# The head of the expert stage made inside the last attention image, and probability transposes placed between the halves of the product with V

## The chip, the cores and the metric

The kernel runs on one core of a Trainium2 chip. The metric is the time of one execution on the device, in microseconds (us); the smaller the better. TensorE (PE) does matmuls and transposes, VectorE (DVE) and ScalarE (ACT) elementwise work, GpSimd (POOL) elementwise work and indirect DMAs, SyncE (SP) issues the plain DMAs.

## The reference

The input is 8 images of 512 channels on 32 x 32 points, so N = 1024 tokens of 512 numbers each. One layer of a metaformer is computed: attention, and then a mixture of experts, each with its residual.

```python
x = x + attention(_ln_c(x), Wq, bq, Wk, bk, Wv, bv, Wo, bo)   # 8 heads of 64
t = tokens(x)                                                 # (8, 1024, 512)
n = _ln_t(t)
affinity = softmax(n @ gate_weight).transpose(0, 2, 1)        # 16 experts
gating, index = top_k(affinity, 128)     # per image and expert
h = gelu(n[index] @ w1 + b1); y = h @ w2 + b2
t = t.at[index].add(gating * y) + ...    # scatter-add into t
```

Everything is float32. Products are made of split numbers: each operand is stored as a high part (rounded to fp32r) and a low part (what the rounding left), and three products of parts replace one.

## The kernel before

The program has two blocks, one after the other, with a barrier of all engines between them. Within a block each engine runs its own instruction list in order, and semaphores written by hand tie the lists together.

**The attention block** goes over the 8 images. For an image it makes 64 units (`UNITS`): unit s is 128 query rows of one head. PE writes the scores of unit s into `S` (L925), DVE takes the row maximum (L741), ACT takes the exponential into `prob` (L533). Two units later PE transposes `prob` in two halves of four 128x128 tiles through the two PSUM banks of `ring` (`turn_probs`, L936; each half waits until DVE has freed its bank), ACT copies the high part to `PT` (L542), DVE subtracts for the low part (L809), and PE multiplies with V in four parts of four matmuls, two parts in each unit (`product_with_v`, L978). For an even unit ACT's copy also waits for `pv_done`, the end of an earlier product that reads the same buffer. Four times an image, the projections of the next head pair stand between (L878).

After the units comes the wrap: the output projection (L1020), the residual and the statistics on DVE (L774, L666), the second normalisation (`inverse_root` L683 to L691, `normalise` L696), the transposes of the normalised tiles (L1076), their product with the gate, the softmax over experts, its transposes (L945) and the store of the affinities (L408). In images 1 to 7 the next image's tiles stand in between; in the last image (b = 7) there are none. `xt` (the image's tokens), `V` and `PT` (the transposed probabilities) are unused then.

The top 128 tokens of each expert are found by rounds of three DVE instructions on half rows (`pick_step`, L100 to L105). For images 0 to 3 these picks are done in the attention block, into `best_a` and `pos_a`.

**The expert block** visits each expert for two groups of four images (a visit v has an expert and a group of G = 4 gathered tiles of 128 tokens). Visits 0 and 1 are experts 0 and 1 on images 0 to 3, visits 2 and 3 the same on images 4 to 7; from expert 2 on the order is regular. At its start the block merges the two half lists of images 0 to 3 (`reverse_second_half`, two PE transposes in `turn_choice`, `join_halves`), which gives the row numbers `idx` and the weights `gates`; POOL then gathers four tiles (`early_gather(0)`, L1275), PE transposes them (`turn`, L1636), ACT and DVE split them (L1375, L1488), and PE runs the two matmul layers (`project_1` L1626, `project_2` L1655). Meanwhile SP loads the weights of expert 0 into `wraw`, and ACT and DVE or POOL split them into `ws` (L1397, L1579, L1326). The picks of images 4 to 7 run on DVE between its other work in visits 0 and 1; when they end, PE can go on to visit 2.

## Time and profile before

| what | value |
|---|---|
| median of 3 runs | 3168.74 us (3167.8 to 3183.52) |
| the profiled execution's own time | 3167.52 us |
| its span, first to last instruction | 3165.6 us |
| mean granted TensorE clock | 0.985 |
| PE busy, DVE busy, ACT busy, POOL busy | 97%, 72%, 58%, 35% |
| last image's last scores, last store of the attention block, first DVE instruction of the expert block | 2294.05, 2352.90, 2355.23 |

The span is what the trace covers; the time of a run is 1.9 us longer. All positions in the text are us from the span's start. A matmul that is called busy is one that is under way, its pipeline's tail included, so that a short stop of PE doesn't show in the busy share; the distance from one group's start to the next shows it.

### The profile page before, as it was taken

Reading aid. Unit: us, or ns where it says so; the run is one execution under the profiler, and the core shown is the slowest. Engines: PE = TensorE matmul, PEld = TensorE weight load, DVE = VectorE, ACT = ScalarE, POOL = GpSimd, SP = SyncE. Lnnn points to the kernel's source line nnn. Section 1 sums busy time; section 2 is a strip of 40 time slices with the busy share of each in tenths; the row PEclk is TensorE's granted clock in tenths of the full one; section 3 lists DMA queues with packets and bytes.
Section 4 is the critical chain, followed back from the end, with each engine's and each line's share of the span. In section 5 each row is a group of like instructions: output and inputs, shape, how many; then the busy total and the mean of one; then the engine's idle time right before and its main releaser. Section 6 shows DMA issues by size and latency. Waiting matters only on the chain. (4 is left out here: it accounts for less than half of the span.)

```text
span 3165.6 us, 49525 instructions
## 1 busy us (share of the span) xinstructions
PE 3065.2 (97%) x18052; PEld 2660.0 (84%) x18052; DVE 2276.1 (72%) x3550; ACT 1833.9 (58%) x3353; POOL 1111.7 (35%) x1123
## 2 busy tenths in 40 slices
PE   6999999999999999999999999999968999999998
PEld 5988889888888888898888888888966788888886
DVE  6878688678768876886787788878846655655653
ACT  4776678477747756784677477567834333333332
POOL 2225223412513251244125132512426444444443
PEclk9999999999999999999999999999978999999999
DMA  7123221321231232213211312312134566566564
GB/s 240 38 61 107 65 61 50 117 68 38 66 128 38 64 110 62 64 51 113 68 38 58 133 42 64 110 34 62 44 114 123 114 148 144 124 146 144 124 147 60
DMA packets 121620, 283.66 MB, mean 90 GB/s; under 512 B 22465, under 2 KB 30657, under 8 KB 110657
## 3 DMA queue, kind: packets, MB, share of 16 engines
q1 hardware_dynamic: 92736, 213.72, 20.8%
q0 software_dynamic: 28672, 67.13, 11.5%
q8 instruction: 133, 2.18, 0.3%
q14 instruction: 79, 0.64, 0.1%
HBM read 173.08 MB, written 74.15 MB: 78 GB/s over the span
## 5 line engine op out<-in xcount | busy, mean ns | idle before, releaser
L809 DVE TENSOR_TENSOR PT<-ring,PT 128x512 fp32r<-128x512 f32 x1024 | 662.3, 686 | 171.0 <-ACT PT L542 167.0
L542 ACT ACTIVATE PT<-ring 128x512 fp32r<-128x512 f32 x1024 | 562.5, 596 | 195.7 <-PE ring L936 184.8
L741 DVE TENSOR_REDUCE nmax<-S 128x1 f32<-128x1024 f32 x512 | 619.8, 1211 | 41.9 <-PE S L925 41.8
L925 PE MATMUL S<-kd,qs 128*128 128x512 f32 x2048 | 602.3, 416 | 9.6 <-ACT prob L533 8.0
L533 ACT ACTIVATE prob<-S,nmax 128x1024 f32<-128x1024 f32 x512 | 573.3, 1120 | 48.1 <-DVE nmax L741 48.1
L978 PEld LDWEIGHTS O<-PT,V 128*128 128x128 f32 x4096 | 550.2, 189 | 40.0
L978 PE MATMUL O<-PT,V 128*128 128x256 f32 x4096 | 570.8, 282 | 0.0
L936 PE MATMUL ring<-ident,prob 128*128 128x128 f32 x4096 | 547.1, 274 | 14.0 <-DVE PT L809 6.9
L471 POOL COPY oS<-oHL 64x256 f32<-64x256 f32 x256 | 100.4, 392 | 1283.1 <-ACT oHL L599 1278.6
L936 PEld LDWEIGHTS ring<-ident,prob 128*128 128x128 f32 x4096 | 458.7, 140 | 53.8 <-issue 44.6
L925 PEld LDWEIGHTS S<-kd,qs 128*128 128x128 f32 x2048 | 349.3, 191 | 60.5 <-ACT prob L533 13.8
L1655 PE MATMUL p<-ws,hT 128*128 128x512 f32 x1536 | 375.9, 397 | 2.4 <-POOL hT L1320 2.4
L1626 PE MATMUL p<-xT,ws 128*128 128x512 f32 x1536 | 357.2, 392 | 4.8 <-DVE xT L1488 3.0
L1626 PEld LDWEIGHTS p<-xT,ws 128*128 128x128 f32 x1536 | 290.5, 189 | 66.6 <-DVE ws L1483 2.3
L1655 PEld LDWEIGHTS p<-ws,hT 128*128 128x128 f32 x1536 | 281.3, 188 | 60.4 <-POOL hT L1320 2.7
L878 PE MATMUL ring<-nT,wqk 128*128 128x512 f32 x1152 | 267.5, 391 | 3.6 <-DVE PT L809 2.6
L1281 POOL DMA_INDIRECT out_dram<-y,idxc x112 | 178.9, 1597 | 229.8 <-ACT y L1401 196.9
L878 PEld LDWEIGHTS ring<-nT,wqk 128*128 128x128 f32 x1152 | 214.4, 188 | 51.3 <-issue 7.9
L1383 ACT ACTIVATE hf<-p,b1s 128x512 f32<-128x512 f32 x128 | 88.1, 688 | 235.8 <-PE p L1626 226.9
L473 POOL TENSOR_TENSOR oT<-oHL,oS 64x256 f32<-64x256 f32 x256 | 188.3, 735 | 20.5
L1020 PE MATMUL S<-wo,nT 128*128 128x512 f32 x768 | 191.3, 399 | 0.0
L878 PE MATMUL O<-PT,nT 128*128 128x512 f32 x768 | 185.1, 397 | 1.7 <-DVE prob L712 1.7
(135 smaller groups left out, 3434.5 us busy)
## 6 DMA issues: line engine op xcount, KB each, us to landing
kd<-kd SPq DMA_DIRECT2D x128, 256.0 KB, 3.7
wraw<-w_dram SPq DMA_DIRECT2D x32, 1024.0 KB, 7.8
wqk<-wqk_split SPq DMA_DIRECT2D x24, 1024.0 KB, 4.8
xt<-x_dram SPq DMA_DIRECT2D x16, 1024.0 KB, 7.5
Rs<-rinv_rows SPq DMA_DIRECT2D x56, 256.0 KB, 3.5
PT<-wv_split SPq DMA_DIRECT2D x7, 2048.0 KB, 8.2
oT<-x_dram SPq DMA_DIRECT2D x24, 512.0 KB, 3.5
out_dram<-oT SPq DMA_DIRECT2D x48, 256.0 KB, 8.1
```

The source lines that it names most:

```text
L473: nc.gpsimd.tensor_tensor(oT[rows, pair, cols], oHL[rows, m % 2, :], oS2[rows, m % 2, :], ALU.add).then_inc(o_sum, 1)
L533: nc.scalar.activation(prob[:, s % 2, :], S[:, s % 2, :], ACT.Exp, bias=nmax[:, s:s + 1], accum_out=rsum[:, s:s + 1]).then_inc(exp_done, 1)
L542: nc.scalar.activation(PT[:, 0, u // 2 % 2, 4 * c:4 * c + 4, u % 2 * P:u % 2 * P + P], ring[:, k % 2, :].rearrange("p (m q) -> p m q", m=4 ...
L741: nc.vector.tensor_reduce(nmax[:, s:s + 1], S[:, s % 2, :], AX.X, ALU.max, negate=True).then_inc(max_done, 1)
L809: nc.vector.tensor_tensor(PT[:, 1, here[0], here[1], here[2]], ring[:, k % 2, :].rearrange("p (m q) -> p m q", m=4), PT[:, 0, here[0], her ...
L878: last_mm = nc.tensor.matmul(dst, l, r, start=(n == 0), stop=(n == len(pairs) - 1))
L925: last_mm = nc.tensor.matmul(S[:, s % 2, 512 * m:512 * m + 512], qs[:, odd, i * P:(i + 1) * P], kd[:, odd, l, 512 * m:512 * m + 512], star ...
L936: last_t = nc.tensor.transpose(ring[:, k % 2, m * P:(m + 1) * P], prob[:, u % 2, (4 * c + m) * P:(4 * c + m + 1) * P], ident)
L978: last_mm = nc.tensor.matmul(O[:, m % 2, 0:QC], V[:, t, head // 2, 2 * (head % 2):2 * (head % 2) + 2, :].rearrange("p h d -> p (h d)"), PT ...
L1020: last_mm = nc.tensor.matmul(S4[:, i % 4, :], oS[:, l, c, i * P:(i + 1) * P], wo[:, w, c, :], start=(c + n == 0), stop=(c == KC - 1 and n ...
L1626: last = nc.tensor.matmul(dst, l, r, start=(n == 0), stop=(n == len(pairs) - 1))
L1655: prod = nc.tensor.matmul(p2[:, j, :], hT[:, l, c, j * P:(j + 1) * P], ws[:, k, w, KC + c, :], start=(c + n == 0), stop=(c == KC - 1 and n ...
```

## The change

It has two parts.

**The head of the expert block goes into the last image.** `xt`, `V` and `PT` are allocated outside both blocks, and the expert block's raw weights, the split weights of even experts, the gathered tiles and `hT` become views of them (`expert_buffers`). In the last image SP loads w1 and w2 of expert 0 into `xt` at the image's start. ACT makes the eight high parts after the first `root` of the wrap, POOL the eight low parts; when these are done SP loads expert 1's raw weights. DVE reverses the half lists of images 0 to 3 in unit 52, PE transposes them in the wrap, DVE joins them after the wrap's last normalisation (`join_a`), and POOL gathers the four tiles of visit 0. The expert block then starts with `turn` of visit 0, without these steps; its ACT and POOL split only expert 1, and DVE's first four picks stand behind the four `turn`s and not between them.

**Transposes in two places.** `turn_and_multiply` put both parts of the product with V before both halves of the transposes; now each half of the transposes stands behind one part.

```diff
+def expert_buffers(V, PT):
+    ws0 = V[:, :, :, :, :].rearrange("p t a w d -> p (t a w d)").rearrange("p (l c f) -> p l c f", l=2, f=FF)
+    flat = PT[:, :, :, :, :].rearrange("p a b t q -> p (a b t q)")
+    half = 2 * HB * C
+    xg = flat[:, 0:half].bitcast(F32).rearrange("p (x j c) -> p x j c", x=2, c=C)
+    hT = flat[:, half:2 * half].rearrange("p (l k t) -> p l k t", l=2, k=KC)
...
 # SP, in an image
+                else:
+                    sp.wait_ge(ring_filled, b * RING + ring_norm(NT - 1) + 1)
+                    sp.dma_start(wraw[:, 0:KC, :], w1[0]).then_inc(w1_first, 16)
+                    sp.dma_start(wraw[:, KC:2 * KC, :], w2[0]).then_inc(w2_first, 16)
...
+                else:
+                    sp.wait_ge(ws_lo_first, 2 * KC)
+                    sp.dma_start(wraw[:, 0:KC, :], w1[1]).then_inc(w_second, 16)
+                    sp.dma_start(wraw[:, KC:2 * KC, :], w2[1]).then_inc(w_second, 16)
                 sp.wait_ge(affT_copied, b * 2 + 2)
                 sp.dma_start(aff_dram[b, :, :], affT).then_inc(aff_out, 16)
...
+                if last:
+                    sp.wait_ge(w_second, 32)
...
 # POOL
                 if not last:
                     low_of_v(b + 1)
+                else:
+                    pool.wait_ge(ring_filled, b * RING + RING)
+                    nc.gpsimd.iota(base_i.rearrange("p (h b e) -> p h b e", h=2, e=E),
...
+                    for c in range(2 * KC):
+                        pool.wait_ge(ws_hi_first, c + 1)
+                        nc.gpsimd.tensor_tensor(ws0[:, 1, c, :], wraw[:, c, :], ws0[:, 0, c, :].bitcast(F32),
+                                                ALU.subtract).then_inc(ws_lo_first, 1)
+                    pool.wait_ge(pv_done, b * BLOCKS + BLOCKS)
+                    pool.wait_ge(chosen_a, 2)
+                    for j in range(HB):
+                        pool.indirect_dma_start(
...
+                    pool.wait_ge(gathered_first, 16 * HB)
...
 # ACT, in the wrap
                         root(1, b * 2 + i, slice(4 * i, 4 * i + 4))
+                        if last and i == 0:
+                            for c in range(2 * KC):
...
+                                nc.scalar.activation(ws0[:, 0, c, :], wraw[:, c, :], ACT.Copy).then_inc(ws_hi_first, 1)
...
 # DVE, in the units
+                    if last and s == UNITS - UP + 4:
+                        a, b_ = slice(0, HROWS), slice(HROWS, P)
+                        dve.wait_ge(picked_a, PICKS * 2 // 3)
+                        nc.vector.tensor_copy(pos_r[a, :], pos_a[a, :])
+                        nc.vector.tensor_copy(pos_r[b_, :], pos_a[b_, ::-1])
+                        nc.vector.tensor_copy(best_r[a, :], best_a[a, :])
+                        nc.vector.tensor_copy(best_r[b_, :], best_a[b_, ::-1]).then_inc(reversed_a, 1)
...
                 if last:
-                    dve.wait_ge(picked_a, PICKS * 2 // 3)
+                    join_a()
                 dve.wait_ge(logits, b + 1)
...
 # PE
                 def turn_and_multiply(u, m, half):
-                    if m >= 0:
-                        for c in range(2):
+                    for c in range(2):
+                        if m >= 0:
                             product_with_v(m, 2 * half + c)
-                    for c in range(2):
                         turn_probs(b, u, c)
...
+                if last:
+                    pe.wait_ge(reversed_a, 1)
+                    pe.wait_ge(ring_lo, b * RING + RING)
+                    nc.tensor.transpose(ring[:, 0, 0:P], pos_r, ident).then_inc(turned_a, 1)
+                    nc.tensor.transpose(ring[:, 1, 0:P], best_r, ident).then_inc(turned_a, 1)
                 pe.wait_ge(t_done, b * NT + NT)
...
 # expert block, DVE
-            reverse_second_half(0, best_a, pos_a)
...
-            join_halves(0)
-            for c in range(KC):
-                dve.wait_ge(ws_hi, c + 1)
-                nc.vector.tensor_tensor(ws[:, 0, 1, c, :], wraw[:, c, :], ws[:, 0, 0, c, :].bitcast(F32),
-                                        ALU.subtract).then_inc(first_w1_lo, 1)
             for j in range(G):
                 turn(0, 0, j)
-                pick(j, j + 1)
+            pick(0, G)
...
 # expert block, POOL
-            pool.wait_ge(chosen, 2)
-            early_gather(0)
-            low_of_weights(0, KC)
...
             early_gather(1)
+            for c in range(4):
+                low_of_weights(c)
             low_of_h(0)
-            low_of_weights(1, 0)
+            for c in range(4, WCH):
+                low_of_weights(c)
             early_scatter(0)
```

On PE in a steady unit of the first image (S is the scores, O the product with V, ring the transposes), the program before has these rows:

```order
L925 MATMUL S<-kd,qs 128x512 x4
L978 MATMUL O<-PT,V 128x256 x8
L936 MATMUL ring<-ident,prob 128x128 x8
L925 MATMUL S<-kd,qs 128x512 x4
L978 MATMUL O<-PT,V 128x256 x8
```

and the changed program these:

```order
L1021 MATMUL S<-kd,qs 128x512 x4
L1074 MATMUL O<-PT,V 128x256 x4
L1032 MATMUL ring<-ident,prob 128x128 x4
L1074 MATMUL O<-PT,V 128x256 x4
L1032 MATMUL ring<-ident,prob 128x128 x4
L1021 MATMUL S<-kd,qs 128x512 x4
```

The first four transposes have moved ahead of the second four matmuls of the product; nothing is added.

On POOL at the end of the last image and the start of the expert block (ws and V hold split weights, xg and PT gathered tiles or `hT`), before:

```order
L477 TENSOR_TENSOR oT<-oT,Rs 64x256
L440 TENSOR_TENSOR nT<-oT,nT 128x256
L122 UNCONDITIONAL_BRANCH
L1268 UNCONDITIONAL_BRANCH
L1346 IOTA base_i 128x128 x2
L1275 DMA xg<-n_rows,idx 128x512 x4
L1326 TENSOR_TENSOR ws<-wraw,ws 128x512 x4
L1275 DMA xg<-n_rows,idx 128x512 x4
L1320 TENSOR_TENSOR hT<-hf,hT 128x512 x4
L1326 TENSOR_TENSOR ws<-wraw,ws 128x512 x8
L1281 DMA out_dram<-y,idx 8192x512 x4
```

and in the changed program:

```order
L516 TENSOR_TENSOR oT<-oT,Rs 64x256
L479 TENSOR_TENSOR nT<-oT,nT 128x256
L535 IOTA prob 128x128
L540 TENSOR_TENSOR V<-xt,V 128x512 x8
L545 DMA PT<-n_rows,idx 128x512 x4
L133 UNCONDITIONAL_BRANCH
L1365 UNCONDITIONAL_BRANCH
L1441 IOTA base_i 128x128
L1372 DMA PT<-n_rows,idx 128x512 x4
L1422 TENSOR_TENSOR ws<-xt,ws 128x512 x4
L1417 TENSOR_TENSOR PT<-hf,PT 128x512 x4
L1422 TENSOR_TENSOR ws<-xt,ws 128x512 x4
```

Eight subtractions and four gathers now stand ahead of the branch that ends the attention block, and four subtractions have gone from behind `hT` to before it.

On PE at the same place (S and ring are the last image's, xr and p the expert block's), before:

```order
L1020 MATMUL S<-wo,nT 128x512 x69
L1076 MATMUL S<-ident,oT 128x128 x8
...
L945 MATMUL O<-ident,aff 16x128 x8
L122 UNCONDITIONAL_BRANCH
L1620 UNCONDITIONAL_BRANCH
L1675 MATMUL xr<-ident,pos_r 128x128
L1676 MATMUL xr<-ident,best_r 128x128
L1636 MATMUL xr<-ident,xg 128x128 x16
L1626 MATMUL p<-xT,ws 128x512 x48
```

and in the changed program:

```order
L1115 MATMUL S<-wo,nT 128x512 x69
L1180 MATMUL ring<-ident,halves 128x128
L1181 MATMUL ring<-ident,halves 128x128
L1171 MATMUL S<-ident,oT 128x128 x8
...
L1041 MATMUL O<-ident,aff 16x128 x8
L133 UNCONDITIONAL_BRANCH
L1700 UNCONDITIONAL_BRANCH
L1716 MATMUL xr<-ident,PT 128x128 x16
L1706 MATMUL p<-xT,V 128x512 x48
```

The two transposes of the half lists have moved ahead of the barrier, into the wrap, and the expert block opens with the sixteen transposes of the gathered tiles.

## Rows read from the trace of the kernel before

**Rows 1.** The page, part 1: busy us, share of the span, instructions.

```profile
PE 3065.2 (97%) x18052; PEld 2660.0 (84%) x18052; DVE 2276.1 (72%) x3550; ACT 1833.9 (58%) x3353; POOL 1111.7 (35%) x1123
```

**Rows 2.** Timeline, steady unit of image 8: start, us, engine, line, operation, count, idle before.

```profile
2120.23 1.17 PE L925 MATMUL S<-kd,qs 128*128 128x512 f32 x4
...
2120.70 1.29 DVE L809 TENSOR_TENSOR PT<-ring,PT 128x512 fp32r<-128x512 f32 x2 [0.32 <-ACT PT L542]
...
2121.23 1.10 PE L978 MATMUL O<-PT,V 128*128 128x256 f32 x8
...
2122.17 1.03 PE L936 MATMUL ring<-ident,prob 128*128 128x128 f32 x8
...
2122.96 1.17 PE L925 MATMUL S<-kd,qs 128*128 128x512 f32 x4
```

**Rows 3.** Timeline, the last scores unit of image 7.

```profile
2008.12 1.17 PE L925 MATMUL S<-kd,qs 128*128 128x512 f32 x4
...
2009.10 1.29 DVE L809 TENSOR_TENSOR PT<-ring,PT 128x512 fp32r<-128x512 f32 x2 [0.98 <-ACT PT L542]
...
2010.08 1.08 PE L936 MATMUL ring<-ident,prob 128*128 128x128 f32 x8
```

**Rows 4.** Timeline of PE, after a projection of image 8.

```profile
2140.34 0.60 PE L936 MATMUL ring<-ident,prob 128*128 128x128 f32 x4
...
2140.70 1.19 PE L978 MATMUL O<-PT,V 128*128 128x256 f32 x8
...
2141.80 1.15 PE L925 MATMUL S<-kd,qs 128*128 128x512 f32 x4
```

**Rows 5.** Timeline, DVE beside POOL after image 7.

```profile
2028.42 1.01 DVE L696 TENSOR_SCALAR xt<-xt,mv,rstd 128x512 f32<-128x512 f32 x1
...
2049.15 1.28 POOL L424 TENSOR_TENSOR V<-prob,V 128x512 fp32r<-128x512 f32 x1 [17.79 <-ACT V L518]
...
2049.41 1.04 DVE L685 TENSOR_TENSOR r<-r 128x4 f32<-128x4 f32 x1
```

**Rows 6.** Timeline, from the last scores of image 8 to its last store.

```profile
2319.71 0.16 DVE L691 TENSOR_TENSOR rstd<-r 128x4 f32<-128x4 f32 x1
...
2321.24 0.53 DVE L696 TENSOR_SCALAR oT<-oT,mv,rstd 128x512 f32<-128x512 f32 x1
...
2326.71 0.69 DVE L774 TENSOR_TENSOR spare<-S,spare 128x512 f32<-128x512 f32 x1 [0.85 <-PE S L1020]
...
2328.69 0.17 DVE L676 TENSOR_SCALAR ve<-mv 128x4 f32<-128x4 f32 x1
...
2352.90 0.32 SPq L408 DMA_DIRECT2D affinities<-oT  x1
```

**Rows 7.** Timeline, start of the expert block.

```profile
2355.23 0.32 DVE L1534 CAST pos_r<-pos_a 64x128 f32<-64x128 uint32 x1 [4.91 <-PEq L122]
...
2358.87 1.17 POOL L1275 DMA_INDIRECT xg<-n_rows,idx  x1 [3.15 <-DVE idx L1561]
2360.02 2.19 ACT L1397 ACTIVATE ws<-wraw 128x512 fp32r<-128x512 f32 x4 [7.15 <-DMA wraw<-w_dram]
...
2370.47 1.94 PE L1636 MATMUL xr<-ident,xg 128*128 128x128 f32 x8 [13.46 <-DMA xg<-n_rows,idx]
...
2372.79 5.03 POOL L1326 TENSOR_TENSOR ws<-wraw,ws 128x512 fp32r<-128x512 f32 x4 [8.73 <-ACT ws L1397]
...
2376.84 12.80 PE L1626 MATMUL p<-xT,ws 128*128 128x512 f32 x48 [1.57 <-DVE xT L1488]
```

**Rows 8.** Stretch by engines: busy us and count, PE clock, DMA share, GB/s.

```profile
2335.00:2340.00 5.00, 5.00 (x26) 5.00 (x25) 0.00 (x0) 1.19 (x2) 0.00 (x0) 0.50 0.01 5
```

**Rows 9.** Timeline, where the second half of the tokens is chosen.

```profile
2392.59 0.69 DVE L1488 TENSOR_TENSOR xT<-xr,xT 128x512 fp32r<-128x512 f32 x1 [5.06 <-ACT xT L1375]
...
2432.28 1.94 PE L1636 MATMUL xr<-ident,xg 128*128 128x128 f32 x8 [4.04 <-issue]
```

More of the change, by code:

```diff
@@ L105, in pick_step, with attention @@
         nc.vector.match_replace(work, top, work, -1.0).then_inc(picked, 1)
+def expert_buffers(V, PT):
[4 more added lines that the diff above has]
+    hT = flat[:, half:2 * half].rearrange("p (l k t) -> p l k t", l=2, k=KC)
+    return ws0, xg, hT
 def half_rows(aff_dram, first, h):
     return aff_dram[first:first + HB, :, HALF * h:HALF * h + HALF].rearrange("b e n -> (b e) n")
-def attention(nc, x, wT, b_row, b_col, gate, out, n2_dram, aff_dram, ident, halves, best_a, pos_a):
+def attention(nc, x, wT, b_row, b_col, gate, out, n2_dram, aff_dram, ident, halves, best_a, pos_a,
+              xt, V, PT, w1, w2, idx, gates):
     wqk_dram, wv_dram = split_weights_dram(nc)
@@ L248, in attention @@
         picked_a = sem("picked_a")
+        reversed_a = sem("reversed_a")
+        base_a = sem("base_a")
+        base_a_f = sem("base_a_f")
+        turned_a = sem("turned_a")
+        rows_a = sem("rows_a")
+        diff_a = sem("diff_a")
+        diff_kept_a = sem("diff_kept_a")
+        chosen_a = sem("chosen_a")
+        w1_first = sem("w1_first")
+        w2_first = sem("w2_first")
+        w_second = sem("w_second")
+        ws_hi_first = sem("ws_hi_first")
+        ws_lo_first = sem("ws_lo_first")
+        gathered_first = sem("gathered_first")
         sp_passed, pool_passed = sem("sp_passed"), sem("pool_passed")
         dve_passed, pe_passed = sem("dve_passed"), sem("pe_passed")
+        ws0, xg, _ = expert_buffers(V, PT)
+        wraw = xt
+        pos_r, best_r, row_c, best_c = [halves[:, CAP * i:CAP * i + CAP] for i in range(4)]
+        diff, first = best_a[:, 0:HROWS], best_a[:, HROWS:2 * HROWS]
+        base_f = prob[:, 0, 0:P]
+        base_i = prob[:, 0, P:2 * P].bitcast(mybir.dt.int32)
         block = ctx.enter_context(nc.Block())
@@ L731, in low_of_proj, with join_a, by_expert @@
                     last_lo.then_inc(ring_lo, 1)
+            def join_a():
+                columns = slice(0, HB)
+                def by_expert(ap):
+                    return ap.rearrange("p (b e) -> p b e", e=E)
+                dve.wait_ge(base_a, 1)
+                nc.vector.tensor_copy(base_f, base_i).then_inc(base_a_f, 1)
+                dve.wait_ge(base_a_f, 1)
+                dve.wait_ge(turned_a, 2)
+                nc.vector.tensor_tensor(row_c, ring[:, 0, 0:P], base_f, ALU.add)
+                nc.vector.tensor_copy(best_c, ring[:, 1, 0:P]).then_inc(rows_a, 1)
+                dve.wait_ge(rows_a, 1)
+                nc.vector.tensor_tensor(diff, row_c[:, 0:HROWS], row_c[:, HROWS:P], ALU.subtract)
+                nc.vector.tensor_tensor(first, best_c[:, 0:HROWS], best_c[:, HROWS:P], ALU.is_ge).then_inc(diff_a, 1)
+                nc.vector.tensor_tensor(gates.rearrange("p (e b) -> p b e", e=E)[:, columns, :],
+                                        by_expert(best_c[:, 0:HROWS]), by_expert(best_c[:, HROWS:P]), ALU.max
+                                        ).then_inc(chosen_a, 1)
+                dve.wait_ge(diff_a, 1)
+                nc.vector.tensor_tensor(diff, diff, first, ALU.mult).then_inc(diff_kept_a, 1)
+                dve.wait_ge(diff_kept_a, 1)
+                nc.vector.tensor_tensor(idx.rearrange("p (e b) -> p b e", e=E)[:, columns, :],
+                                        by_expert(diff), by_expert(row_c[:, HROWS:P]), ALU.add).then_inc(chosen_a, 1)
             def pick_a(n):
@@ L1428, in expert @@
                         weigh(v, g, j, gatec[:, k, G * g + j:G * g + j + 1])
-            for c in range(KC):
-                high_of_weights(0, c)
             for j in range(G):
                 turn(0, 0, j)
-                high_of_weights(0, KC + j)
             act.wait_ge(b12_in[0], 32)
+            for c in range(4):
+                high_of_weights(c)
             for m in range(KC):
@@ L1459, in _ @@
                 turn(2, 0, j)
-            act.wait_ge(chosen, 4)
+            act.wait_ge(chosen, 2)
             for v in (2, 3):
@@ L1629, in turn @@
             def turn(e, v, x, j):
-                if j == 0:
-                    pe.wait_ge(gathered[x], e * (16 * G) + 16 * G)
+                if j == 0 and (x == 1 or type(v) is not int or v > 0):
+                    pe.wait_ge(gathered[x], e * (16 * G) + 16 * G * x)
                 if type(v) is not int or v > 0 or j >= 2:
```

167 lines of the change are left out of this document (78 added, 89 removed).

## The prediction, made before the changed kernel was run

> **What bounds the kernel now.** The page's first part comes first: PE is under way 97% of the span, DVE 72%, ACT 58% [rows 1]. That share hides short stops, so the timeline is read next, by the distance between the starts of PE's groups. In a steady unit PE's scores start at 2120.23, the product with V at 2121.23, the transposes at 2122.17, the next scores at 2122.96 [rows 2]: 1.00 + 0.94 + 0.79 = 2.73 us, and each group starts as the one before it leaves off. So in the units PE itself is the limit, and a gain elsewhere is worth nothing there. DVE is close behind: it idles 0.32 us in this unit [rows 2].
>
> The one long hole of PE lies where the blocks meet. The last store of the attention block is issued at 2352.90 [rows 6], DVE begins the expert block at 2355.23, POOL issues the first gather at 2358.87, and PE starts on the gathered tiles at 2370.47, 13.46 us idle, released by the gather; the first projection starts at 2376.84 [rows 7]. A second, smaller hole is at 2432.28, where PE waited 4.04 us before the tiles of visit 2 [rows 9].
>
> **The change part by part.**
>
> *The head.* Block begin, merge, gather issue and gather landing go from PE's path. PE can turn the tiles as soon as the block begins, at about 2355.4 by DVE's first start [rows 7]. It saves 2370.47 - 2355.4 = 15.1 us. From there to the projection it was 6.37 us [rows 7]; DVE's first picks no longer stand between the turns, worth 0.1. Together 15.2 us. The turns and the start of the projection run at the low PE clock in both: the clock was already 0.50 at 2335 [rows 8] and the first 48 matmuls took 12.80 us [rows 7]; I count no gain from the clock.
>
> Does it last? DVE's picks for images 4 to 7 must end before visit 2. They start after the turns, so they come 12.8 us earlier and not 15.2, but DVE idled 5.06 us before its next fixed task at 2392.59 [rows 9], so 2.4 of these 5.06 are used and none of the gain. After that DVE's picks follow PE's visit 0 as before, then run on end to end, so the chosen rows and visit 2 come 15.2 us earlier too. POOL's splits of expert 1 (5.03 us for four [rows 7]) now stand partly ahead of `hT`, in time that POOL waited. What visit 1 gains by that ends in front of the same gather, where PE already waits 4.04 us [rows 9], so it is worth nothing.
>
> *What the moved work costs in the last image.* SP's two loads at the image's start take the place of the x loads of other images. The later two and the gathers move 3 MB from about 2333 on, when the DMA engines are otherwise busy 1% [rows 8]; they have until 2352.90 [rows 6]. SP's wait for POOL's low parts stands ahead of the affinity store, which can't go before 2352.90; the low parts are done by about 2330. PE's two small transposes fit in a wait before the normalised tiles. `join_a` stands between DVE's last normalisation and the gate's logits, which come at the end of the wrap. All this I take as hidden. If the loads or gathers were late, the block would end late; queued behind that is everything.
>
> The four reversing copies in unit 52 are not hidden: four instructions like the first at 2355.23, 0.32 us [rows 7], some 1.0 us in sum, against 0.32 idle in the unit [rows 2]. DVE's low part is late by the rest, and PE waits for it: +0.6 us (bounds 0 and 1.3).
>
> The eight subtractions on POOL run beside DVE's wrap. Rows show what that does: a DVE instruction of normally 0.16 us, begun at 2049.41 beside a POOL subtraction of 1.28 us, took 1.04 and ended with it; a normalisation took 1.01 [rows 5] and not 0.53 [rows 6]. In the last image POOL did nothing then. Now ACT's high parts, 2.19 us for four [rows 7], start after the root at about 2318.9, and POOL, 5.03 us for four [rows 7], is busy from 2319.5 to 2329.6 without a gap. DVE's L691 at 2319.71 [rows 6] is held to 2320.8. Then three times DVE does a tile and its statistics (two of 0.69, 1.33 with overlap) and a normalisation that can only end behind a POOL instruction. A round of 1.8 us becomes two POOL periods, 2.6: tile 7 comes at 2320.8 + 7.8 = 2328.6 where it stood at 2326.71 with 0.85 idle [rows 6], so 1.9 late, and the variance behind it at 2328.69 [rows 6] 2.3 late. The second root, the table load and the whole chain of tiles and gate to 2352.90 hang on it. PE's longer wait may also bring its clock down a little earlier: 0.5 more. **+2.8 us**, bounds 0 (every instruction slips into a gap) and 10 (DVE held over the whole train of 10.1 us).
>
> The Trainium skill, page "SBUF — State Buffer", section "Who interferes with whom", has a rule that speaks against this move: VectorE (with two SBUF inputs or in a 2-port mode) and GpSimd share a port pair, and whoever issues first holds it for its whole instruction. The 1.04 us agrees. By the rule alone each DVE instruction waits at most for one of POOL's, as I have counted; that a train lets DVE in between its members no row here shows.
>
> *The order of the transposes.* No work is added; in 55 units of each image, 440 in all, PE changes over twice more. After a projection the transposes and the product stand the other way round: four transposes start at 2140.34, the product at 2140.70, the scores at 2141.80 [rows 4]. That is 1.46 us for what costs 0.40 + 0.94 = 1.34 in a steady unit [rows 2], and part of the 0.12 is a wait for DVE. So a unit pays between 0 and 0.12 us. The first half of the transposes also needs its `ring` bank half a product (0.47 us) earlier, at 2121.70. The bank is free when DVE's first low part ends, half of 1.29 after 2120.70 [rows 2], near 2121.4, plus some 0.15 for the signal: it just fits. I take 0.01 us a unit, near the lower end, since the transposes' side shows no loss (0.36 against 0.40): **+4.4 us**.
>
> In the last scores unit of each image it doesn't fit. There DVE's low parts start at 2009.10 [rows 3], because ACT's copy waits for a product that ends late. The bank is free at about 2009.93; the half would come at 2010.08 - 0.47 = 2009.61 [rows 3] and waits 0.32 us, and the second half of the product with it. With a little more for the units before: 0.35 x 8 = **+2.8 us**.
>
> What could it give? ACT could begin the first copy of odd units up to 0.4 us earlier, but PE never waits for it in a steady unit [rows 2], so nothing.
>
> Sum: -15.2 + 0.6 + 2.8 + 4.4 + 2.8 = -4.6 us. Against the profiled execution's 3167.5: 3162.9. The median of the runs shown is 1.2 us above that execution, so the forecast is **3164 us**.
>
> **The rivals.**
> 1. *Nothing is given back*: the order costs nothing and POOL's train doesn't touch what DVE is late with. 3167.5 - 15.2 + 0.6 + 1.2 = 3154. For it: DVE has 0.85 us of slack in the wrap [rows 6] and the transposes' side shows no loss [rows 4]. Against: the held instructions of [rows 5].
> 2. *The order gains*: earlier copies let DVE run ahead and the small stops around the projections (0.1 to 0.3 us) shrink. With 0.2 us at each of 24 projections, 4.8 us, on top of rival 1: 3149. For it: PE does wait there [rows 4]. Against: those stops hang on copies of even units, which the order doesn't move.
> 3. *POOL's train starves DVE*: L691 waits to 2329.6, all of the wrap comes 10 us later: 7.2 more than forecast, 3171. For it: no gap between POOL's four in 5.03 us [rows 7].
> 4. *Slower*: each changeover or each late bank costs PE 0.06 us in every one of 440 units, 26.4 us in place of 4.4: 3186. The point from which it decides is 0.02 us a unit (the other terms leave a gain of 9.0, and 440 x 0.02 = 8.8); from 0.056 on it is slower by over 0.5%. The rows allow up to 0.12 [rows 4].
> 5. *The head doesn't start earlier*: the attention block ends late since it now waits for gathers and 2 MB of weights. If it ends as late as the gathers once landed, little is left: 3172 or more. Against it: empty DMA engines [rows 8].
>
> **How the numbers follow.** Forecast 45% (its own range 3158 to 3169), rival 1 15%, rival 2 20%, rival 3 8%, rival 4 8%, rival 5 4%. About 0.5% (15.8 us) is what a measurement here can tell from no change. Faster by more than it, under 3153, is rival 2 with a bit of rival 1: 0.22. Slower, over 3184.6, is rival 4's upper part and mishaps: 0.06. The rest, 0.72, within. The range reaches down to rival 2 at 3149, less one, and up past rivals 3 and 5: 3148 to 3174; about 0.16 is left out.
>
> **What the profile of the changed kernel would show.** The head: PE's first group on gathered tiles within 0.5 us of the block's first instruction, its first projection 6.3 us later, and visit 2 as much earlier as visit 0. The wrap: eight POOL subtractions from about 2319.5, DVE normalisations of about 1 us beside them, and from tile 7 to the affinity store as long as before. The order: the distance between two scores 2.74 in place of 2.73 in steady units, and 0.3 more in the last scores unit. The prediction would be wrong if that distance changed by 0.03 us either way, if DVE were held for more than one POOL instruction at a time, or if the affinity store were no longer the last thing that the attention block waits for.

## The result, and the profile after

| what | before | changed |
|---|---|---|
| median, 20 runs each | 3168.00 us | 3154.76 us |
| lowest and highest run | 3154.81, 3185.35 | 3148.28, 3162.86 |
| the profiled execution's own time | 3167.52 | 3148.29 |
| its span | 3165.6 | 3146.2 |
| mean granted clock | 0.985 | 0.990 |

The ratio is 0.996, with a 95% interval of 0.9946 to 0.9973: 13 us faster (9 to 17). That is 0.42%, inside the 0.5% that the forecast called no change; the interval's end reaches 0.54%. The forecast was 3164 us, the range 3148 to 3174; the time lies in the range, 9 us below the forecast.

The page of the changed kernel, part 1, answers to [rows 1]; no engine's share moved by more than one point:

```profile
PE 3052.1 (97%) x18052; PEld 2648.7 (84%) x18052; DVE 2279.3 (72%) x3547; ACT 1853.2 (59%) x3353; POOL 1115.9 (35%) x1127
```

The timeline of the changed kernel, PE, a steady unit of image 8. It answers to [rows 2]: the four groups of the new order, each starting as the one before it leaves off.

```profile
2108.25 1.17 PE L1021 MATMUL S<-kd,qs 128*128 128x512 f32 x4
2109.25 0.62 PE L1074 MATMUL O<-PT,V 128*128 128x256 f32 x4
2109.72 0.60 PE L1032 MATMUL ring<-ident,prob 128*128 128x128 f32 x4
2110.07 0.71 PE L1074 MATMUL O<-PT,V 128*128 128x256 f32 x4
2110.62 0.60 PE L1032 MATMUL ring<-ident,prob 128*128 128x128 f32 x4
2110.98 1.17 PE L1021 MATMUL S<-kd,qs 128*128 128x512 f32 x4
```

The same timeline after the last scores of image 7, for [rows 3]. Two groups of transposes wait for DVE, and the output projection starts 2001.53 - 1995.88 = 5.65 us after the last scores, where the kernel before took 2013.46 - 2008.12 = 5.34 (second fence, PE of the kernel before):

```profile
1995.88 1.17 PE L1021 MATMUL S<-kd,qs 128*128 128x512 f32 x4
...
1997.68 0.63 PE L1032 MATMUL ring<-ident,prob 128*128 128x128 f32 x4 [0.17 <-DVE PT L905]
...
2000.01 0.63 PE L1032 MATMUL ring<-ident,prob 128*128 128x128 f32 x4 [0.31 <-DVE PT L905]
...
2001.53 0.70 PE L1115 MATMUL S<-wo,nT 128*128 128x512 f32 x2
```

```profile
2013.46 2.30 PE L1020 MATMUL S<-wo,nT 128*128 128x512 f32 x9
```

Unit 52 of image 8 in the changed kernel, DVE: the four reversing copies, and the low part behind them for which PE waited 1.77 us (its row is in the second fence).

```profile
2254.08 0.21 DVE L896 CAST halves<-pos_a 64x128 f32<-64x128 uint32 x1
2254.30 0.75 DVE L897 CAST halves<-pos_a 64x128 f32<-64x128 uint32 x1
2255.06 1.33 DVE L898 COPY halves<-best_a 64x128 f32<-64x128 f32 x1
2256.41 0.22 DVE L899 COPY halves<-best_a 64x128 f32<-64x128 f32 x1
```

```profile
2257.50 0.63 PE L1032 MATMUL ring<-ident,prob 128*128 128x128 f32 x4 [1.77 <-DVE PT L905]
```

The last wrap of the changed kernel, for [rows 6]: POOL's eight subtractions, which follow each other without a gap and are called the train from here on, and DVE beside it. The last row is DVE's first instruction of the softmax, after its long idle stretch.

```profile
2309.40 10.35 POOL L540 TENSOR_TENSOR V<-xt,V 128x512 fp32r<-128x512 f32 x8 [2.08 <-ACT V L691]
```

```profile
2309.43 1.29 DVE L753 TENSOR_SCALAR r<-rstd 128x4 f32<-128x4 f32 x1
2310.76 1.21 DVE L755 TENSOR_TENSOR rstd<-r 128x4 f32<-128x4 f32 x1
2312.00 0.69 DVE L863 TENSOR_TENSOR oT<-S,oT 128x512 f32<-128x512 f32 x1
...
2313.34 1.39 DVE L760 TENSOR_SCALAR oT<-oT,mv,rstd 128x512 f32<-128x512 f32 x1
2314.65 0.68 DVE L863 TENSOR_TENSOR oT<-S,oT 128x512 f32<-128x512 f32 x1
...
2319.96 0.68 DVE L863 TENSOR_TENSOR spare<-S,spare 128x512 f32<-128x512 f32 x1
...
2342.80 0.29 DVE L953 TENSOR_REDUCE gmax<-O 128x8 f32<-128x128 f32 x1 [15.80 <-PE O L974]
```

The last store and the start of the expert block, for [rows 7] and [rows 9]: SP's store, then PE's turns of visit 0, the first projection and the turn of visit 2.

```profile
2347.22 0.32 SPq L445 DMA_DIRECT2D affinities<-oT  x1
```

```profile
2349.99 1.94 PE L1716 MATMUL xr<-ident,PT 128*128 128x128 f32 x8 [3.42 <-PEq L133]
...
2355.95 1.65 PE L1706 MATMUL p<-xT,V 128*128 128x512 f32 x3 [1.41 <-DVE xT L1574]
...
2411.04 1.29 PE L1716 MATMUL xr<-ident,PT 128*128 128x128 f32 x8 [3.88 <-issue]
```

In the stretch of [rows 8] the DMA engines now carry the last of the loads and gathers (share 0.22 in place of 0.01):

```profile
2335.00:2340.00 5.00, 5.00 (x26) 5.00 (x26) 0.00 (x0) 1.29 (x3) 0.00 (x0) 0.50 0.22 86
```

Cut at places that both traces have, the two profiled executions differ as follows (own reading of start times, us).

```
                                                       before   changed  difference
start of the span to the first scores of image 8       2085.78  2073.88   -11.90
first to last scores of image 8                         208.27   209.79    +1.52
last scores of image 8 to the affinity store             58.85    63.55    +4.70
affinity store to the first projection                   23.94     8.73   -15.21
first projection to the end                             788.75   790.21    +1.46
```

Most of the first line isn't the change. The last line isn't shown to be the change's either: two profiles of one and the same kernel, the one with both moves (below), have 787.86 and 791.37 there, and the order alone, with the old head, has 790.85. In the trace of before the granted clock fell to 0.50 (the lower of the two levels, 1.2 in place of 2.4 GHz) at the ends of images 4 and 5, while PE worked on the gate's narrow products. The first fence has these two drops. The second has the changed kernel in another execution, its second profile: full clock in the first row, and a drop at the end of image 7 in the second.

```profile
1213.00:1226.00 13.00, 13.00 (x52) 11.83 (x51) 3.72 (x7) 4.49 (x9) 0.00 (x0) 0.50 0.01 2
1503.20:1513.30 10.10, 10.10 (x47) 9.71 (x47) 4.64 (x11) 2.39 (x4) 0.00 (x0) 0.50 0.01 2
```

```profile
2060.00:2070.00 10.00, 10.00 (x74) 9.17 (x73) 6.50 (x13) 5.92 (x10) 0.00 (x0) 1.00 0.40 100
2071.50:2084.00 12.50, 12.50 (x51) 11.43 (x50) 5.52 (x12) 3.98 (x8) 0.00 (x0) 0.50 0.00 1
```

Columns: the stretch, its us, busy us and count of PE, PE's weight loads, DVE, ACT and POOL, the granted clock, the DMA share, GB/s. The starts of image 5 in the two kernels are 1.45 us further apart than those of image 4, and the starts of image 6 another 8.87 (5.30 of them in the units of image 5, into which the first drop reaches). That is 10.3 us of the 19.4 between these two executions. The experiments say whether that belongs to the change.

### The profile page after: what moved, and what is told of

The parts are those of the page before. It is cut to its first block and busy times, and to the rows that moved or that the text cites. A ratio compares the mean times of both kernels' runs of the same rounds, so it can differ in the third digit from the quotient of the medians.

```text
span 3146.2 us, 49509 instructions
## 1 busy us (share of the span) xinstructions
PE 3052.1 (97%) x18052; PEld 2648.7 (84%) x18052; DVE 2279.3 (72%) x3547; ACT 1853.2 (59%) x3353; POOL 1115.9 (35%) x1127
## 5 line engine op out<-in xcount | busy, mean ns | idle before, releaser
L905 DVE TENSOR_TENSOR PT<-ring,PT 128x512 fp32r<-128x512 f32 x1024 | 676.7, 686 | 167.0 <-ACT PT L598 149.2
L598 ACT ACTIVATE PT<-ring 128x512 fp32r<-128x512 f32 x1024 | 582.9, 598 | 177.5 <-PE ring L1032 95.3
L1074 PE MATMUL O<-PT,V 128*128 128x256 f32 x4096 | 673.3, 289 | 0.0
L1032 PE MATMUL ring<-ident,prob 128*128 128x128 f32 x4096 | 614.1, 273 | 19.3 <-DVE PT L905 16.6
L1074 PEld LDWEIGHTS O<-PT,V 128*128 128x128 f32 x4096 | 575.6, 189 | 40.1
L1021 PE MATMUL S<-kd,qs 128*128 128x512 f32 x2048 | 597.8, 413 | 10.3 <-ACT prob L589 8.5
L1032 PEld LDWEIGHTS ring<-ident,prob 128*128 128x128 f32 x4096 | 465.0, 139 | 58.4 <-issue 47.4
L1021 PEld LDWEIGHTS S<-kd,qs 128*128 128x128 f32 x2048 | 346.4, 189 | 60.7 <-ACT prob L589 14.7
L1706 PE MATMUL p<-xT,V 128*128 128x512 f32 x768 | 183.5, 399 | 4.7 <-DVE xT L1574 2.8
L1735 PE MATMUL p<-ws,PT 128*128 128x512 f32 x768 | 187.2, 396 | 0.8 <-POOL PT L1417 0.8
L1735 PE MATMUL p<-V,PT 128*128 128x512 f32 x768 | 187.9, 397 | 0.0
L1592 DVE TENSOR_TENSOR y<-p,b2s 128x512 f32<-128x512 f32 x128 | 88.3, 690 | 131.6 <-PE p L1735 131.6
```

The costliest lines, as they stand in the source:

```text
L598: nc.scalar.activation(PT[:, 0, u // 2 % 2, 4 * c:4 * c + 4, u % 2 * P:u % 2 * P + P], ring[:, k % 2, :].rearrange("p (m q) -> p m q", m=4 ...
L905: nc.vector.tensor_tensor(PT[:, 1, here[0], here[1], here[2]], ring[:, k % 2, :].rearrange("p (m q) -> p m q", m=4), PT[:, 0, here[0], her ...
L1021: last_mm = nc.tensor.matmul(S[:, s % 2, 512 * m:512 * m + 512], qs[:, odd, i * P:(i + 1) * P], kd[:, odd, l, 512 * m:512 * m + 512], star ...
L1032: last_t = nc.tensor.transpose(ring[:, k % 2, m * P:(m + 1) * P], prob[:, u % 2, (4 * c + m) * P:(4 * c + m + 1) * P], ident)
L1074: last_mm = nc.tensor.matmul(O[:, m % 2, 0:QC], V[:, t, head // 2, 2 * (head % 2):2 * (head % 2) + 2, :].rearrange("p h d -> p (h d)"), PT ...
L1706: last = nc.tensor.matmul(dst, l, r, start=(n == 0), stop=(n == len(pairs) - 1))
```

## The experiments

Ten runs, each kernel beside the kernel before on its chip, whose medians were 3166.45 (first four), 3168.45 (next four) and 3167.15 (last two). "Wrap" is the distance from the last scores of image 8 to the affinity store, "tile 7" that from the last scores to DVE's residual of tile 7, "drops" the number of falls of the clock at the ends of images 1 to 7 in the profiled execution.

```
kernel                     median (runs)   interval of the ratio  units of img 8  tile 7  wrap   drops
before                     see above                              208.27          32.66   58.85  2
changed                    3154.76 (20)    0.9946 to 0.9973       209.79          36.29   63.55  0
order alone                3163.15 (12)    0.9972 to 0.9999       207.85          32.98   60.34  1
head alone                 3158.54 (12)    0.9965 to 1.0004       209.97          35.94   63.21  2
low parts on DVE           3147.02 (6)     0.9914 to 0.9957       209.58          32.99   60.15  1
copies behind the units    3150.49 (11)    0.9929 to 0.9965       207.75          36.25   63.51  1
both moves                 3150.59 (7)     0.9917 to 0.9972       208.71          32.98   58.68  3
POOL's train in pairs      3153.10 (12)    0.9939 to 0.9971       210.68          34.01   61.46  2
copies in unit 51          3153.62 (9)     0.9920 to 0.9967       208.30          36.30   63.56  1
changed, again             3153.77 (12)    0.9944 to 0.9979       214.45          36.29   63.55  1
both moves, again          3150.63 (10)    0.9927 to 0.9962       207.73          32.96   60.24  2
changed, third time        3153.86 (12)    0.9945 to 0.9978       209.78          36.30   63.56  2
```

Where a drop falls at the end of image 7, it still lasts at the first units of image 8 and lengthens them (208.71, 210.68, 214.45).

**The order alone.**

```diff
-                    if m >= 0:
-                        for c in range(2):
+                    for c in range(2):
+                        if m >= 0:
                             product_with_v(m, 2 * half + c)
-                    for c in range(2):
                         turn_probs(b, u, c)
```

> The kernel before with only the new order of the product's parts and the transposes. Theory A (read from the two traces): the order costs nothing; the distance between two scores in a steady unit goes from 2.75 to 2.73-2.74, an image's units get about 0.4 us shorter, 1 to 3 us over the program, and the profile is 1 to 3 us below before's floor of 3155. Theory B (the prediction's): 0.01 us more a unit and 0.35 us at each last scores unit, +7.2 us. Theory C: what the traces showed at images 4 and 5 (two drops of the granted clock to 0.5 in before, 10.3 us together, none in the changed kernel) is also the order's: then no drop at the ends of images 1 to 7 in this kernel, and a median 6 to 12 us below before's. If drops show up in this kernel at the ends of images, C falls and they come by chance.

A faint gain: the ratio's interval ends just below 1, and the prediction's +7.2 lies outside it. The distance between two scores in steady units has the median 2.744 us before and 2.727 here; taken over the 400 such units of the profiled changed kernel the mean falls from 2.746 to 2.733, 0.013 a unit. Its units are 0.42 us shorter in image 8 (207.85 against 208.27). But tile 7 comes 0.32 us later after the last scores, as does the output projection in the fence above. Theory A holds for the units; theory B holds for the last scores unit and falls for the rest. The wrap is 1.5 us longer than before's, of which tile 7 explains 0.3; the rest is taken up in the part on the prediction. Theory C falls as it stands (no drop at all): the clock dropped at the end of image 3. Its weaker form, fewer drops, comes back below.

**The head alone**, the changed kernel with the old order.

> The changed kernel with the old order of product and transposes: the head alone. Theory A: -15.2 at the start of the expert block, +2.0 in unit 52 and +4.3 to 4.7 in the last wrap, so 8.5 to 9 us less than before where no clock drop differs; steady units at 2.75 as in before, and 1 to 3 us above the changed kernel. Theory B (the prediction): -15.2 + 0.6 + 2.8 = -11.8 against before, so 7.2 us faster than the changed kernel. Theory C: clock drops to 0.5 at the ends of images 4 and 5 come back, and the median is 10 us above the changed kernel's.

The median is 7.9 us below before's, though by its interval the gain can't be told from nothing. The units of image 8 have no drop in them and are 1.70 us longer than in before; the wrap is 4.36 longer. With -15.2 at the block's start that is -9.1, close to theory A's 8.5 to 9. Tile 7 comes 35.94 - 32.66 = 3.3 us later than before. Theory B falls, since this kernel isn't faster than the changed one. Of theory C one drop is back, at the end of image 5, with another at image 1, each 3.4 us long; the 10 us are not: against before on the same chip it stands 5.3 us above the changed kernel. Head and order by themselves give -7.9 and -3.3, together -11.2, against -13.2 for both at once: they add up, as well as medians of 12 runs can tell.

**The low parts on DVE.** POOL's loop is left out, and DVE, behind the merge, gets

```diff
                 if last:
                     join_a()
+                    for c in range(2 * KC):
+                        dve.wait_ge(ws_hi_first, c + 1)
+                        nc.vector.tensor_tensor(ws0[:, 1, c, :], wraw[:, c, :], ws0[:, 0, c, :].bitcast(F32),
+                                                ALU.subtract).then_inc(ws_lo_first, 1)
```

> The changed kernel with the eight low parts of expert 0's weights made by DVE behind the merge, where it idles 15.8 us, and none by POOL in the wrap. Theory A (POOL's train holds DVE, one POOL instruction each time): the DVE instructions after the root fall from 1.29, 1.21 and 1.4 to 0.16 and 0.53 us, tile 7 comes 3.5 to 4.5 us earlier, the affinity store follows the last scores after about 59 us in place of 63.55, and the kernel is about 4 us faster than the changed one. Eight low parts of about 0.69 take DVE 5.5 us, expert 1's loads start about 6.5 us later and still end before the block. Rival D: the wrap's length is set by PE's projection and the stores and not by DVE: under 1 us. Rival E: the later loads end the block later, 0 to 6 us slower.

The timeline of this kernel, DVE in the last wrap:

```profile
2312.66 0.17 DVE L749 TENSOR_SCALAR r<-rstd 128x4 f32<-128x4 f32 x1
2312.87 0.16 DVE L751 TENSOR_TENSOR rstd<-r 128x4 f32<-128x4 f32 x1
...
2314.40 0.53 DVE L756 TENSOR_SCALAR oT<-oT,mv,rstd 128x512 f32<-128x512 f32 x1
...
2319.89 0.69 DVE L859 TENSOR_TENSOR spare<-S,spare 128x512 f32<-128x512 f32 x1 [0.86 <-PE S L1115]
...
2326.82 4.95 DVE L949 TENSOR_TENSOR V<-xt,V 128x512 fp32r<-128x512 f32 x8
```

The two short instructions are back at 0.17 and 0.16, the normalisation at 0.53, and PE is again what tile 7 waits for (0.86 us, as the 0.85 of [rows 6]). Tile 7 is 36.29 - 32.99 = 3.3 us earlier, the store 3.4. DVE's eight low parts cost 4.95 us of a 15.8 us hole, and the later loads of expert 1 delay nothing: the first turn follows the store after 2.76 us as in the changed kernel. Theory A holds, a little under its lower end (3.5); D and E fall.

**The reversing copies behind the units**, after the last reciprocal.

```diff
-                    if last and s == UNITS - UP + 4:
...
+                if last:
+                    a, b_ = slice(0, HROWS), slice(HROWS, P)
+                    dve.wait_ge(picked_a, PICKS * 2 // 3)
+                    nc.vector.tensor_copy(pos_r[a, :], pos_a[a, :])
...
                 if not last:
                     inverse_root(0, b + 1, slice(0, NT))
```

> The changed kernel with the four reversing copies behind the last reciprocal of the units, where DVE idles 6.75 us, and not in unit 52. Theory A: unit 52 takes 2.73 again in place of 4.69, the last scores of image 8 come 2.0 us earlier, nothing in the wrap gets later: 2 us faster than the changed kernel. Rival F: the time comes back, since DVE or ACT is late for another reason at unit 52 or the wrap waits for the last POOL work: no change, with PE waiting elsewhere.

The units of image 8 are 209.79 - 207.75 = 2.04 us shorter, and the wrap is as long as before the move (63.51). Theory A; F falls.

**The copies one unit earlier**, in unit 51, where POOL has nothing to do.

```diff
-                    if last and s == UNITS - UP + 4:
+                    if last and s == UNITS - UP + 3:
```

> The changed kernel with the four reversing copies one unit earlier, where POOL does nothing for 4.2 us. Theory A: the copies take 0.21 to 0.23 us each as at the start of the old expert block, 0.9 to 1.0 in sum, and PE loses 0.5 to 0.9 us at that unit: the prediction's 0.6. The 1.4 us more of unit 52 was POOL's. So about 1.3 us less than the changed kernel. Rival H (the copies themselves cost it, the queue behind them has no slack): the unit takes 4.5 or more again though no copy is held.

```profile
2257.07 0.21 DVE L896 CAST halves<-pos_a 64x128 f32<-64x128 uint32 x1
2257.29 0.22 DVE L897 CAST halves<-pos_a 64x128 f32<-64x128 uint32 x1
2257.53 0.22 DVE L898 COPY halves<-best_a 64x128 f32<-64x128 f32 x1
2257.76 0.23 DVE L899 COPY halves<-best_a 64x128 f32<-64x128 f32 x1
```

DVE's timeline of this kernel: the same four copies take 0.88 us where they took 2.51 in unit 52. The units of image 8 are 208.30, against 207.75 with the copies out of the units altogether: 0.55 us is what four free copies cost, and 209.79 - 208.30 = 1.5 is what POOL added. Theory A; H falls. The medians (3153.62 and 3153.77 for the changed kernel beside it) can't tell 1.5 us.

**POOL's train in pairs**, the same work in four instructions.

```diff
-                    for c in range(2 * KC):
-                        pool.wait_ge(ws_hi_first, c + 1)
...
+                    for c in range(0, 2 * KC, 2):
+                        pool.wait_ge(ws_hi_first, c + 2)
+                        nc.gpsimd.tensor_tensor(ws0[:, 1, c:c + 2, :], wraw[:, c:c + 2, :],
```

> The changed kernel with the same eight subtractions on POOL made as four instructions of 128x1024 (about 2.53 us each) in place of eight of 128x512. Theory A (DVE is held until POOL's instruction under way ends): the two short DVE instructions after the root take 2.5 and 2.4 us in place of 1.29 and 1.21, the three normalisations beside the train up to 1.6 us, and the last tile comes 1 to 2.5 us later. Rival G (each held instruction pays a fixed 1.1 us, or DVE shares the port by bytes): the same 1.29 and 1.21 us as with eight, no change of the last tile.

```profile
2320.23 9.98 POOL L540 TENSOR_TENSOR V<-xt,V 128x1024 fp32r<-128x1024 f32 x4 [2.66 <-ACT V L692]
```

```profile
2319.88 0.16 DVE L756 TENSOR_TENSOR rstd<-r 128x4 f32<-128x4 f32 x1
...
2321.41 1.51 DVE L761 TENSOR_SCALAR oT<-oT,mv,rstd 128x512 f32<-128x512 f32 x1
...
2324.17 1.31 DVE L761 TENSOR_SCALAR oT<-oT,mv,rstd 128x512 f32<-128x512 f32 x1
...
2326.72 1.28 DVE L761 TENSOR_SCALAR oT<-oT,mv,rstd 128x512 f32<-128x512 f32 x1
```

The expectation missed its main point: waiting for two high parts moved the train's start behind L756, so the two short instructions weren't held at all, and tile 7 came 2.3 us earlier and not later. The rest still answers the question. By their single rows the first three POOL instructions end at 2322.64, 2325.19 and 2327.71; the held normalisations end at 2322.92, 2325.47 and 2328.00, each 0.28 to 0.29 us later. With eight instructions it is the same: POOL's end at 2314.45, 2317.13 and 2319.76, the normalisations at 2314.73, 2317.41 and 2320.04. DVE is held until the instruction under way ends, and then finishes. The ends follow POOL's, and the durations (1.28 to 1.51) follow from where the normalisation began; the wait isn't a fixed charge, and G falls.

**Both moves together**, the low parts on DVE and the copies behind the units.

> The changed kernel with both moves: the eight low parts on DVE behind the merge and the reversing copies behind the units. Theory A: the two costs lie at different places and add up; unit 52 takes 2.73, the last tile comes 33.0 us after the last scores in place of 36.3, so 3.3 + 2.0 = 5.3 us less than the changed kernel, a median near 3149 and the lowest run near 3143. Rival: copies and low parts disturb each other or the wrap's start, and less than 4 us is left.

The segments add up: tile 7 comes after 32.98 us in the first profile, and the units of image 8, where a drop reached in (208.71), take 207.73 in the second. The medians differed by only 3 us, with three drops in the first profile, so both kernels ran once more, side by side.

> The kernel of e5_both once more, beside the changed kernel on one chip: the first profile of it had three drops of the granted clock at the ends of images, and its median (3150.59) stood only 3 us below the changed kernel's. Theory A: by its segments it is 5.3 us faster (3.3 in the wrap, 2.0 in unit 52), and over all runs of both kernels the medians differ by 3 to 7 us. Rival: under 2 us, the segments' gain comes back as more clock drops.

> The changed kernel once more, on the chip of the other three, so that they can be compared with it and not only with the kernel before. Median 3152 to 3157, lowest 3148 to 3150. Whether the granted clock drops at the ends of images 1 to 7 is chance: a profile of this kernel may show such drops though the first showed none; if it again shows none in this and none in the other three, the change has a part in it.

> The changed kernel a third time, for the comparison with the kernel with both moves: median 3152 to 3157, and at the ends of images 0 to 3 clock drops, at other images than in the first two profiles.

Over all runs the kernel with both moves has the median 3150.59 (17 runs, lowest 3141.96) and the changed kernel 3154.10 (44 runs, lowest 3148.28): 3.5 us less, 95% interval of the difference 0.1 to 7.7 (resampled). The segments say 5.3. It is faster than the kernel before and, by an interval that just clears zero, than the changed one; either move alone (3147.02 in six runs, 3150.49 in eleven) can't be told from it by the medians, only by the segments.

The number and the place of the drops vary in one and the same kernel: none, one (image 7) and two (images 1 and 5) in the three profiles of the changed one, three and two in those with both moves. They came with either order of the transposes. So no single drop can be laid to the change. Whether the new order makes them rarer is open. The mean clock of the runs is 0.9858 for the kernel before (76 runs) and 0.9865 with the order alone (12), which can't be told apart. It is 0.9863 for the head alone (12), and 0.9880 for the kernels that have the head, the new order and POOL's eight subtractions (64). That pair differs, but two runs of the twelve make most of it.

## Why the prediction was right in its verdict and 9 us off in its time

The time lies in the range because the range was 26 us wide. The forecast change, -4.6 us, lies outside the measured interval of -9 to -17. By the segments, the costs of the copies and the train were 1.4 and 1.6 us too low, and that hid part of the 7.9 us by which the order was missed.

**The head: right.** From the store to the first projection 8.73 us in place of 23.94, the 15.2 predicted. That it fits to the tenth is luck: PE's first group starts 2.77 us after the store where it started 17.57 after it, 14.8 saved and not 15.1, and from there to the projection it is 5.96 us and not 6.37, 0.4 saved and not 0.1. Visit 2's turn follows the first projection after 55.09 us where it took 55.44 ([rows 7] to [rows 9]), so the gain lasts, as the argument on DVE's picks said. Loads, gathers, merge and the two transposes are hidden: the affinity store is still the last thing. Rival 5 falls.

**The four copies: mechanism right, size off.** The term was +0.6 with the bounds 0 and 1.3; it measured 2.0, above the upper bound. What failed is the duration: the row of 0.32 us came from a place where POOL was idle. With POOL idle the term is 0.55. In unit 52 POOL's work held two of the copies, 1.6 us longer in sum: they end 0.09 and 0.08 us after POOL instructions do (2255.04 after 2254.96, 2256.39 after 2256.31).

**POOL's train: mechanism right, a little low.** Tile 7 was to be 1.9 us late and is 3.3. The prediction had one short DVE instruction held; two were (1.29 and 1.21), each by a POOL instruction of its own. From there to the store, it had 0.9 more; the whole wrap is 4.7 longer, of which 0.3 is the order's. About 1.1 is left. It goes with the clock and is not shown to be the train's: the order alone, with no train, has a wrap 1.5 us longer than before's and a tile 7 that is 0.3 later, so 1.2 is left there too. Before's gate began 37.2 us after the last scores and the clock fell at 38.5; with the order alone it fell at 36.1, ahead of the gate at 37.5. The kernel with both moves shows both cases: in its first profile the gate's first products, 37.5 us after the last scores, still ran at full clock, which fell at 39.3 us, and the wrap took 58.68; in its second the clock fell at 37.1 and the wrap took 60.24, with tile 7 at the same distance. With the low parts alone on DVE it fell at 37.7 and the wrap took 60.15. The stretches of these kernels, the first with both moves (first profile), the second with the low parts on DVE, each from the gate's first products on:

```profile
2330.50:2332.30 1.80, 1.57 (x15) 1.60 (x15) 1.75 (x6) 0.58 (x3) 0.00 (x0) 1.00 1.04 382
2332.60:2337.00 4.40, 4.40 (x24) 4.40 (x23) 4.37 (x11) 0.99 (x3) 2.55 (x2) 0.50 0.49 168
```

```profile
2324.70:2329.00 4.30, 4.30 (x22) 4.30 (x23) 4.20 (x14) 0.66 (x2) 1.15 (x1) 0.50 0.72 262
```

The changed kernel's gate starts later (40.8) and found the low clock in all three profiles (falls at 35.9 to 38.3). Rival 3 falls: DVE got in after each POOL instruction.

The Trainium skill, page "SBUF — State Buffer", section "Who interferes with whom", says that whoever issues first keeps the shared port pair for its whole instruction, and that a DVE instruction with at most one SBUF input, outside the 2-port modes, isn't touched. The trace agrees with both: the two short held instructions end within 0.03 us of POOL's and the normalisations 0.28 behind them, and L863, which reads one operand from PSUM, took 0.69 us at 2312.00 and 0.68 at 2314.65, in the middle of the train.

**The order of the transposes: this is the step that failed.** "I take 0.01 us a unit, near the lower end: +4.4 us" had no room for a gain, since the bounds were 0 and 0.12. Measured: -0.013 us a steady unit, -0.44 us in an image's units, -3.5 in all, 7.9 from the forecast. The changeovers that it feared cost nothing: by single starts, the step across from the transposes back to the product is 0.03 + 0.20 us in the changed kernel, and a transpose's step of 0.11 and a product's of 0.12 make the same 0.23. That the units became shorter, and didn't stay the same, I can place (product and transposes together take 1.726 in place of 1.737 us, the scores 1.007 in place of 1.010) but not explain. The single starts behind [rows 4] also show what its 0.12 was: 0.04 comes from taking half of 0.79 for four transposes (the step from a group's last transpose to the next group is only 0.03 us, and the next group's first step is longer for it, 0.20 in place of 0.12), and 0.08 is the step from the product's last matmul to the scores, 0.195 us where a step within the product is 0.118. The new order has no such step in a steady unit; the scores follow transposes there.

**The last scores unit: right.** +0.35 an image was forecast for the late ring bank; 0.31 was measured, 2.5 in all.

**The sum.** -15.2 + 2.0 + 3.3 + 1.1 + 2.5 - 3.5 = -9.8, where the forecast had -4.6; from the median of before it gives 3158 us. The profiled pair differs by 19.4, of which 10.3 is the two drops of the clock in before's execution and 9.1 is left. The medians say -13.2, with -9 and -17 as the ends of the interval. The changed kernel's other two sets of runs say -14.7 and -13.3, so the 3.4 us between -9.8 and -13.2 is probably more than noise.

Two things may be in it. The 1.1 stands only against an execution of before whose gate still found the full clock; the order alone had the low one. The other is fewer drops. By its mean clock a run of before (76 runs) has about 90 us at the low clock and one of the changed kernel (44) about 77, reckoned as 2 x (1 - clock) x time. In the profiles the last wrap and the expert block hold 70.6 of them in before (75.2 with the order alone) and 61.7 to 64.4 in the changed kernel. That leaves the drops of the changed kernel between 0 and 7 us shorter in sum than before's. Among runs of one kernel a us at the low clock goes with 0.42 to 0.46 us of time, so this is worth up to 3 us, an estimate. That it is the order's or the head's doing isn't shown.

By the number, what happened is nearest to rival 1 (3154), but not by its path: the train and the copies cost 6.4 us by the segments, and the order gave back only 3.5 - 2.5 = 1.0 net. Rival 4 falls, and rival 2's way of gaining too: the distance between scores with a projection between them, which was to shrink, went from 16.05 to 16.11 us in image 7; the gain came in the steady units.

## What to carry to other kernels

Before work goes to POOL, look at what DVE does then: beside a train of POOL instructions a short SBUF-to-SBUF instruction of DVE can take as long as one POOL instruction (1.29 us in place of 0.17), and a duration read where POOL was idle is no price for a place where it isn't. If DVE has a hole of its own later in the same stretch, the work is free there (4.95 us of low parts in a hole of 15.8). For a reordering that adds no work, put a gain among the bounds as well, however small a unit's share is: 440 units turn 0.01 us into 4.

## What the runs showed of the hardware that was not expected

- Four transposes between the halves of a product of eight matmuls cost PE nothing; the unit got 0.013 us shorter (2.746 to 2.733, 400 units).
- POOL work on buffers that DVE doesn't touch made copies of 0.22 us into 0.75 and 1.33: in a unit with 0.32 us of slack [rows 2] the four took 2.51 us and PE lost 2.0.
- The hold goes both ways: of the train's eight subtractions the fifth and the seventh, which began while DVE was in a normalisation, took 1.49 and 1.46 us, the others 1.26 to 1.30.
- The clock drops at the ends of images differ from execution to execution of one and the same program. One, at the end of image 7, cost about 6 us: 1.4 until the first scores of image 8, and 214.45 against 209.79 in its units. The run's time goes with its mean clock (3141.96 us at 0.991 and 3162.40 at 0.983 for one kernel), and a difference of 3.5 us took 17 and 44 runs to show where the segments of one profile each show it at once.
